# Doubled weight halves side by side in one tile, and projection units and x transposes in other slots

**Trace summary.** How to read it: one execution, slowest core, us unless ns; L and a number is a source line. 1 busy time by engine, 2 the same in 40 slices (tenths; PEclk the granted TensorE clock), 3 DMA queues, 4 the chain that set the end, 5 groups by cost and what they waited for, 6 DMA issues and landing times. The chain is left out here.

```text
span 2253.1 us, 59558 instructions
## 1 busy us (share of the span) xinstructions
PE 1973.7 (88%) x23772; PEld 1479.2 (66%) x23772; DVE 1431.2 (64%) x2966; ACT 1415.9 (63%) x2495; POOL 1504.6 (67%) x1383
## 2 busy tenths in 40 slices
PE   2789998989999888899989989998998899975998
PEld 2567676666666666667666666666666676643887
DVE  4456765666665655676666666666556666546997
ACT  2466766666666666676666666666666666643665
POOL 1566676667666776777666766676666766645786
PEclk7799999999999999999999999999999999987999
DMA  4332333323333323233333233333323233201110
GB/s 140 86 83 69 81 79 89 73 68 87 93 69 86 93 60 90 65 85 79 90 72 81 77 90 74 81 93 74 83 68 97 65 87 72 49 1 57 38 47 29
DMA packets 170025, 168.87 MB, mean 75 GB/s; under 512 B 88054, under 2 KB 110838, under 8 KB 169500
## 3 DMA queue, kind: packets, MB, share of 16 engines
q1 hardware_dynamic: 169708, 165.01, 29.3%
q0 software_dynamic: 48, 0.13, 0.1%
HBM read 63.33 MB, written 17.83 MB: 36 GB/s over the span
## 5 line engine op out<-in xcount | busy, mean ns | idle before, releaser
L596 POOL TENSOR_SCALAR probs<-probs,rinv 128x1024 f32<-128x1024 f32 x512 | 615.0, 1203 | 581.8 <-DVE rinv L913 579.0
L906 DVE CUSTOM_DVE_ANT_0 s_ps<-s_ps,mask_bias 128x1024 f32<-128x1024 f32 x512 | 629.9, 1230 | 402.1 <-PE s_ps L689 389.7
L844 ACT ACTIVATE probs<-s_ps,low 128x1024 f32<-128x1024 f32 x512 | 568.6, 1111 | 2.4 <-DVE low L906 2.4
L704 PE MATMUL m_ps<-pt,v_sb 128*64 128x512 f32 x2048 | 475.5, 607 | 0.9 <-DVE pt L875 0.9
L875 DVE COPY pt<-t_ps 128x512 f32<-128x512 f32 x512 | 350.2, 684 | 111.3 <-PE t_ps L672 99.2
L672 PEld LDWEIGHTS t_ps<-ident,probs 64*128 64x128 f32 x8192 | 327.9, 143 | 129.3 <-issue 121.0
L672 PE MATMUL t_ps<-ident,probs 64*128 64x64 f32 x8192 | 359.8, 228 | 22.4 <-DVE pt L875 18.1
L815 ACT ACTIVATE pt<-t_ps 128x512 f32<-128x512 f32 x512 | 305.9, 597 | 81.9 <-PE m_ps L704 54.8
L634 PE MATMUL m_ps<-ctx_hi,wk_hi 64*128 64x256 f32 x1024 | 178.6, 327 | 177.4 <-DMA wk_lo<-wk_lo 171.1
L704 PEld LDWEIGHTS m_ps<-pt,v_sb 128*64 128x64 f32 x2048 | 138.1, 139 | 271.7 <-issue 271.6
L794 ACT ACTIVATE unit_raw<-m_ps 128x512 f32<-128x512 f32 x192 | 114.7, 597 | 295.6 <-PE m_ps L634 295.6
(11 more groups left out here) (149 smaller groups left out, 4867.6 us busy)
## 6 DMA issues: line engine op xcount, KB each, us to landing
q_hi<-q_hi SPq DMA_DIRECT2D x128, 128.0 KB, 2.4
q_lo<-q_lo SPq DMA_DIRECT2D x128, 128.0 KB, 2.4
raw_w<-in_wq SPq DMA_DIRECT2D x32, 256.0 KB, 3.1
raw_w<-in_wk SPq DMA_DIRECT2D x32, 256.0 KB, 2.7
wq_hi<-wq_hi SPq DMA_DIRECT2D x64, 128.0 KB, 2.4
wq_lo<-wq_lo SPq DMA_DIRECT2D x64, 128.0 KB, 2.4
raw_in<-in_ctxT SPq DMA_DIRECT2D x32, 256.0 KB, 4.0
raw_w<-in_wv SPq DMA_DIRECT2D x32, 256.0 KB, 3.0
```

The lines of the kernel that those rows point to most:

```text
L596: pool.tensor_scalar(tile, tile, rinv[:, t:t + 1], 1.0, ALU.mult, ALU.mult).then_inc(normed, 1)
L704: last = pe.matmul(out, now[:, g, 2 * j + r], chunk, start=j == 0, stop=j == QT - 1)
L844: act.activation(probs[:, t % (2 * QT)], s_ps[:, t % 2], ACT.Exp, bias=low[:, t:t + 1], scale=-1.0, accum_out=rowsum[:, t:t + 1]).then_inc ...
L906: dve.tensor_tensor_reduce(out=tile, in0=tile, in1=bias, scale=1.0, scalar=LARGEST, op0=ALU.add, op1=ALU.min, accum_out=low[:, s:s + 1]).t ...
```

**Timings so far.**

- time, median of 3: 2249.96 us (2249.0 to 2253.41)
- profiled execution: 2255.51 us, span 2253.1 us
- busy: PE / DVE / ACT / POOL: 88% / 64% / 63% / 67%
- mean granted TensorE clock: 0.938
- copies of wk: 512 DMAs of 32 KB, 1.9 to 2.0 us to landing
- copies of wq and wv: 256 DMAs of 128 KB, 2.3 to 2.4 us to landing
- load of a row tile of x: 32 DMAs of 128 KB, 3.1 us to landing

**Task.**

```python
x = x + xattn(layernorm(x), ctx, mask, Wq, Wkv, Wout, b_out)   # (8,512,256), ctx (8,1024,256)
x = x + ffn(layernorm(x), ln1_g, ln1_b, w1, b1, ln2_g, ln2_b, w2, b2)
# xattn: q = x Wq^T; k, v = split(ctx Wkv^T); softmax(q k^T / 8 + mask) v; Wout and b_out
# ffn: layernorm, ternary w1 (256 -> 1024), gelu, layernorm, ternary w2 (1024 -> 256)
```

**Modification.** The hi and lo parts of wq, wk and wv, and of q, lie side by side in one tile, so that one DMA copies both: wq, wv and each half of q take 2 copies instead of 4, wk takes 4 instead of 16. Units change slots: v(0,0) comes to slot 0 of its own step, where v(1,0) had been in slot 15; v(0,1), v(0,2) and v(0,3) go to 5, 7 and 9, the first key unit of the next step from 9 to 11, and the output units from 11 and 12 to 12 and 15. The x transposes go from slot 6 to slot 14, and the store of the result to the end of the sync queue's body. POOL splits weights at the start of a slot, and wo in slot 1 instead of 15. The loop runs one step longer.

```diff
-UNITS = {0: ("v", 0, 1), 1: ("q", 0, 1), 3: ("k", 0, 2), 4: ("k", 0, 3), 5: ("v", 0, 2), 7: ("v", 0, 3),
-         8: ("q", 1, 0), 9: ("k", 1, 0), 11: ("o", -1, 0), 12: ("o", -1, 1), 13: ("k", 1, 1), 15: ("v", 1, 0)}
-X_UNIT = 6
+UNITS = {0: ("v", 0, 0), 1: ("q", 0, 1), 3: ("k", 0, 2), 4: ("k", 0, 3), 5: ("v", 0, 1), 7: ("v", 0, 2),
+         8: ("q", 1, 0), 9: ("v", 0, 3), 11: ("k", 1, 0), 12: ("o", -1, 0), 13: ("k", 1, 1), 15: ("o", -1, 1)}
+X_UNIT = 14
...
-JOBS = {0: [("us", -1, 0)], 2: [("wq", 1, 0)], 5: [("wk", 1, 0)], 8: [("us", -1, 1)], 10: [("wv", 1, 0)],
-        15: [("wo", 0, 0)]}
+WEIGHT_SPLITS = {1: ("wo", -1, 0), 2: ("wq", 1, 0), 5: ("wk", 1, 0), 10: ("wv", 1, 0)}
+VALUE_SPLITS = {0: ("us", -1, 0), 8: ("us", -1, 1)}
...
-    for n in range(-1, STEPS + 1):
+    for n in range(-1, STEPS + 2):
...
-        wk_hi, wk_lo = (sb(f"wk_{x}", [P, CHUNKS, QUAD * DH], F32R) for x in ("hi", "lo"))
+        wk_both = sb("wk_both", [P, HALVES, 2, DC, QUAD * DH], F32R)
+        wk_hi, wk_lo = wk_both[:, :, 0], wk_both[:, :, 1]
...
                 wait_step(sp, split[kind], at, 2, 4)
-                for w in (hi, lo):
-                    for t in range(HALVES):
-                        own, other = slice(t * DH, (t + 1) * DH), slice((1 - t) * DH, (2 - t) * DH)
-                        if kind != "wk":
-                            sp.dma_start(w[own, DC:CHUNKS].bitcast(F32), w[other, 0:DC].bitcast(F32))\
+                for t in range(HALVES):
+                    own, other = slice(t * DH, (t + 1) * DH), slice((1 - t) * DH, (2 - t) * DH)
+                    if kind != "wk":
+                        sp.dma_start(w[own, 1].bitcast(F32), w[other, 0].bitcast(F32))\
+                            .then_inc(doubled[kind], 16)
+                    else:
+                        to = w[own, 1].rearrange("p x c (a h d) -> p (x c a) h d", a=PAIR, h=2)
+                        src = w[other, 0].rearrange("p x c (a h d) -> p (x c a) h d", a=PAIR, h=2)
+                        for h in range(2):
+                            sp.dma_start(to[:, :, h].bitcast(F32), src[:, :, 1 - h].bitcast(F32))\
                                 .then_inc(doubled[kind], 16)
-                        else:
-                            to = w[own, DC:CHUNKS].rearrange("p c (a h d) -> p c a h d", a=PAIR, h=2)
-                            src = w[other, 0:DC].rearrange("p c (a h d) -> p c a h d", a=PAIR, h=2)
-                            for h in range(2):
-                                for c in range(DC):
-                                    sp.dma_start(to[:, c, :, h].bitcast(F32), src[:, c, :, 1 - h].bitcast(F32))\
-                                        .then_inc(doubled[kind], 16)
...
-                double_weights(at, "wq")
                 for kind, m in TILES_IN[RAW:2 * RAW]:
                     load_tile_in(at, kind, m)
+                double_weights(at, "wq")
                 load_weights(at, "wv", 1)
                 double_weights(at, "wk")
                 store_tile_of_y(at)
                 for kind, m in TILES_IN[2 * RAW:]:
                     load_tile_in(at, kind, m)
-                store_tile_of_xn(at)
                 double_queries(at, 1, 0)
                 load_weights(at, "wo", 0)
                 double_weights(at, "wv")
+                store_tile_of_xn(at)
```

More of the change, by code:

```diff
@@ L317, in attention_stage @@
         xn_hi, xn_lo = (sb(f"xn_{x}", [P, CHUNKS, TOKENS], F32R) for x in ("hi", "lo"))
-        wq_hi, wq_lo = (sb(f"wq_{x}", [P, CHUNKS, QUAD * DH], F32R) for x in ("hi", "lo"))
-        wk_hi, wk_lo = (sb(f"wk_{x}", [P, CHUNKS, QUAD * DH], F32R) for x in ("hi", "lo"))
-        wv_hi, wv_lo = (sb(f"wv_{x}", [P, CHUNKS, QUAD * DH], F32R) for x in ("hi", "lo"))
+        wq_both = sb("wq_both", [P, HALVES, 2, DC, QUAD * DH], F32R)
+        wq_hi, wq_lo = wq_both[:, :, 0], wq_both[:, :, 1]
+        wk_both = sb("wk_both", [P, HALVES, 2, DC, QUAD * DH], F32R)
+        wk_hi, wk_lo = wk_both[:, :, 0], wk_both[:, :, 1]
+        wv_both = sb("wv_both", [P, HALVES, 2, DC, QUAD * DH], F32R)
+        wv_hi, wv_lo = wv_both[:, :, 0], wv_both[:, :, 1]
         wo_hi, wo_lo = (sb(f"wo_{x}", [P, PAIR, D], F32R) for x in ("hi", "lo"))
-        q_hi, q_lo = (sb(f"q_{x}", [P, PAIR, 2, NQ], F32R) for x in ("hi", "lo"))
+        q_both = sb("q_both", [P, 2, PAIR, 2, NQ], F32R)
+        q_hi, q_lo = q_both[:, 0], q_both[:, 1]
         k_hi, k_lo = (sb(f"k_{x}", [P, QUAD, 512], F32R) for x in ("hi", "lo"))
@@ L415, in double_weights @@
                     return
-                hi, lo = {"wq": (wq_hi, wq_lo), "wk": (wk_hi, wk_lo), "wv": (wv_hi, wv_lo)}[kind]
+                w = {"wq": wq_both, "wk": wk_both, "wv": wv_both}[kind]
                 wait_step(sp, split[kind], at, 2, 4)
-                for w in (hi, lo):
-                    for t in range(HALVES):
-                        own, other = slice(t * DH, (t + 1) * DH), slice((1 - t) * DH, (2 - t) * DH)
-                        if kind != "wk":
-                            sp.dma_start(w[own, DC:CHUNKS].bitcast(F32), w[other, 0:DC].bitcast(F32))\
-                                .then_inc(doubled[kind], 16)
-                        else:
-                            to = w[own, DC:CHUNKS].rearrange("p c (a h d) -> p c a h d", a=PAIR, h=2)
-                            src = w[other, 0:DC].rearrange("p c (a h d) -> p c a h d", a=PAIR, h=2)
-                            for h in range(2):
-                                for c in range(DC):
-                                    sp.dma_start(to[:, c, :, h].bitcast(F32), src[:, c, :, 1 - h].bitcast(F32))\
-                                        .then_inc(doubled[kind], 16)
+                for t in range(HALVES):
[8 more added lines that the diff above has]
+                            sp.dma_start(to[:, :, h].bitcast(F32), src[:, :, 1 - h].bitcast(F32))\
+                                .then_inc(doubled[kind], 16)
             def load_tile_in(at, kind, m):
@@ L480, in double_queries @@
                 wait_step(sp, done["q"], at, PAIR, PAIR * dn + m + 1)
[L481 to L484, removed]
+                for t in range(HALVES):
+                    own, other = slice(t * DH, (t + 1) * DH), slice((1 - t) * DH, (2 - t) * DH)
+                    sp.dma_start(q_both[own, :, m, 1].bitcast(F32), q_both[other, :, m, 0].bitcast(F32))\
+                        .then_inc(q_copied[m], 16)
             def body(at):
                 b, q = at
+                if step(at) > STEPS:
+                    return
                 for kind, m in TILES_IN[:RAW]:
@@ L531, in operands @@
                 return u_raw[:, m], u_hi[:, m], u_lo[:, m]
-            hi, lo = {"wq": (wq_hi, wq_lo), "wk": (wk_hi, wk_lo), "wv": (wv_hi, wv_lo), "wo": (wo_hi, wo_lo)}[kind]
-            return raw_w[:, WEIGHTS.index(kind) % 2].rearrange("p (c n) -> p c n", c=DC), hi[:, 0:DC], lo[:, 0:DC]
+            hi, lo = {"wq": (wq_hi[:, 0], wq_lo[:, 0]), "wk": (wk_hi[:, 0], wk_lo[:, 0]),
+                      "wv": (wv_hi[:, 0], wv_lo[:, 0]), "wo": (wo_hi, wo_lo)}[kind]
+            return raw_w[:, WEIGHTS.index(kind) % 2].rearrange("p (c n) -> p c n", c=DC), hi[:], lo[:]
         def tile_operands(kind, m):
@@ L558, in _, with round_and_rest, split_weights, split_values @@
             pool.wait_ge(half_set, 1)
[L560 to L568, removed]
-                wait_step(pool, loaded[kind], at, 16, 16 * (dn + 1))
[L570 to L577, removed]
+            def round_and_rest(at, kind, dn, m):
+                src, hi, lo = operands((kind, dn, m))
+                if is_first(at):
+                    wait_split(pool, at, kind, dn, 2 * m)
+                pool.tensor_scalar(hi, src, 1.0, 1.0, ALU.mult, ALU.mult).then_inc(split[kind], 1)
+                if not is_first(at):
+                    wait_split(pool, at, kind, dn, 2 * m + 1)
+                    pool.tensor_tensor(lo, src, hi.bitcast(F32), ALU.subtract).then_inc(split[kind], 1)
+            def split_weights(at, kind, dn, m):
+                wait_step(pool, loaded[kind], at, 16, 16 * (dn + 1))
+                reader = kind[1]
+                wait_step(pool, unit[reader], at, PER_QUAD[reader], PER_QUAD[reader] * dn)
+                round_and_rest(at, kind, dn, m)
+            def split_values(at, kind, dn, m):
+                wait_step(pool, u_ready, at, QUAD, QUAD * dn + 2 * (m + 1))
+                wait_step(pool, u_half_ready, at, QUAD, QUAD * dn + 2 * (m + 1))
+                pool.tensor_tensor(u_raw[:, m], u_raw[:, m], u_half[:], ALU.add).then_inc(u_summed, 1)
+                wait_step(pool, u_summed, at, PAIR, PAIR * dn + m + 1)
+                if m == 0:
+                    wait_step(pool, unit["o"], at, PER_QUAD["o"], PER_QUAD["o"] * dn)
+                round_and_rest(at, kind, dn, m)
             def body(at):
@@ L581, in body @@
                 for s in range(SLOTS):
+                    if s in WEIGHT_SPLITS and has_job(at, *WEIGHT_SPLITS[s][:2]):
```

(22 more changed lines are left out.)

**Outcome.** Faster: a run takes 9.4% less time than it did.

The changed kernel takes 2040.11 us (2033.67 to 2043.98 in 4 runs) against 2249.66 us (2249.0 to 2253.41 in 4 runs): a ratio of 0.9063, 95% interval 0.9037 to 0.9088. It is 209.6 us faster.

A forecast was written before the change was run, and what follows sets the result against it. TensorE was taken to set the pace in the attention stage. From 2250 us, less 171 of waits, less 75 of clock, plus 20 of new waiting gave 2024 us, between 1985 and 2080.

The forecast's parts named there:

- The main cause: TensorE's wait for the doubled wk at the next step's first key unit, slot 9, goes in every step: minus 171 us.
- either part alone nearly suffices: At the wk wait, four copies instead of sixteen, or the key unit in slot 11, would each almost remove it.
- price of 0.65 us per issue: On the sync queue, each wk copy descriptor takes about 0.65 us to issue, sixteen before the change.
- the 2.6 us that it gave: On the sync queue, issuing the four merged wk copies takes about 2.6 us.
- The clock: TensorE's lower clock after each wk wait goes with the wait: 75 us taken, from estimates of 54 to 98.
- The new wait: Sync queue loads the next x row late, behind the slot 15 store, so VectorE waits at slot 0: plus 20 us.
- The sync queue's wait, once per batch, for the store of the x tile: Once per batch the sync queue waits for that store to land before loading xn; within the 20 us.

**Why the prediction was right, and where its reason was not.**

**The main cause.** The kernel is faster because TensorE no longer waits in every step for the doubled wk: 32 waits, 171.1 us, fell to one of 1.5 us, and the clock lost behind them came back. The sixteen small copies of wk held the sync queue for 11.2 us in each step, and TensorE reached the key unit before they had landed. With the merged copies alone, in the old slots and the old order, the kernel took 2011.65 us, so the fewer copies carry the whole gain by themselves. With the units moved and wk still copied by sixteen DMAs it took 2058.64 us, and the wait was gone from the steps there too, by a margin of under 2 us in the step looked at. The prediction had said that either part alone nearly suffices, and both runs bear it out. Its price of 0.65 us per issue was that of the second eight copies (5.16 us); over all sixteen it was 0.70 us. The four merged ones took 2.68 us, near the 2.6 us that it gave, so nothing hung on this.

**The clock.** The prediction gave 75 us to the clock that falls after each wait. The same matmuls took 67.3 us less, 1906.4 after 1973.7. The granted clock was 0.61 in the 4.3 us after one such wait, mostly its lower level of 1.2 GHz, and in the middle of the attention stage it is 0.99 after the change, where it had been 0.95. With the merged copies alone the same matmuls took 75.9 us less (1897.8), so 75 was right for the removed wait, and the full change gave some 8 us of it back. Why it did is open: its profiled run was the slowest of its four, with a mean clock of 0.976 where the others had 0.977 to 0.980, so a part can be spread between executions.

**The new wait: wrong cause, and a size that came near by luck.** The prediction set 20 us against the gain because the sync queue, which now waits for the x tile in slot 15, would load the next row of x too late for VectorE. New idle time of TensorE came to 26.7 us, but not for that. This is the step of the prediction that failed. The load is issued later, as it said, but in the attention's steps from 160 us on still 2.8 to 5.7 us before VectorE's statistics of that row, and it took 2.7 us (median) to landing. VectorE's waits for the row grew only from 7.3 to 12.8 us, seven of them, up to 1.35 us, in steps that take tiles, and with the statistics a slot later, which takes all but 7.4 us at the very start away, the kernel took 2040.76 us, no less than the full change. The sync queue's wait, once per batch, for the store of the x tile did come (7 waits, 10.4 us), but ScalarE waited no longer than before for the tiles loaded behind it (17.2 us after 17.1, nearly all at the start).

In its place TensorE waits for VectorE's copies of the transposes: 45.0 us after 18.1. The growth has two parts.

The smaller part is shown by a run. POOL now gets three splits in slots 0 to 2 (the attention output, wo, wq) and works without a pause through slot 6 (1033.93 to 1056.2 us in the step looked at); it was busy in 5.00 of the 5.00 us from 1044 to 1049. VectorE waits in slot 4 of each of the 32 steps for POOL's `x_rstd`, the factor that the normalisation of x needs, 40.3 us in all (before the change 5.1 us in 9 waits), and then its normalisation runs beside POOL's next instruction and takes 1151 instead of 397 ns (medians). The copy of the transposes behind it is late. In the step behind each step that takes tiles TensorE waits 1.13 us for it, 7.9 us in all. With that normalisation moved to slot 8 these waits were gone, the instruction took 395 ns, and the kernel took 2026.77 us, 13 us less.

The Trainium skill, "SBUF — State Buffer", section "Who interferes with whom", states that VectorE and GpSimd share one pair of ports to SBUF, that instructions such as `tensor_scalar` can enter a mode that needs it, and that the one that comes second is blocked until the first has ended. This case's trace agrees in that the normalisation, 0.40 us when it is alone, ended 0.15 us after the POOL instruction that ran beside it.

The larger part, 31.9 us where it had been 12.7, stands in the one step in four that takes the tiles of the next batch, where VectorE makes the low parts of the tiles before it copies the transposes. It did not change when the normalisation was moved (31.9 us), and with the merged copies alone it was 9.6 us. So it comes from the moved units or the new orders, and not from POOL's `x_rstd`.

**What stays open.** The full change is 28.5 us slower than the merged copies alone, and the run with the later normalisation takes back 13 of them. The rest stands mostly in the step that takes the next batch's tiles. From one statistics of x to the next, such a step took 57.8 us with the full change, 56.6 with the later normalisation and 54.4 with the copies alone. In the same steps VectorE's `ctx_lo`, the low part of a context tile, took 1326 ns (median) with the full change, 1306 with the later normalisation, 886 with the copies alone and 684 before. A busy POOL beside it would explain that as well, but no run took it away alone. Late tiles are a second candidate: ScalarE waited 19.3 us for context tiles with the full change and 9.6 with the copies alone. No run put the old order of the sync queue back by itself.

**The sum.** 2250 less 171, less 75, plus 20 gave 2024; measured terms are less 171.1, less 67.3 and plus 26.7, which is 2038 from 2249.66, near the 2040.11 measured. The miss of 16 us lies mostly in the clock (8) and in the new idle time (7).

**What to carry to other kernels.**

Where one wait ends last in every step, look at the queue that feeds it: many small copies cost their issue time in series (0.70 us each here), and laying their sources side by side so that a quarter of the copies does the same shortened 11.2 us to 2.7. A change that bundles such a repair with moves of other work should be tried part by part: here the repair alone was 28.5 us better than the bundle. When splits of work are moved on an engine that is 70% busy, see which slots it is behind in, and who asks it for a small result just there; and look at the rare steps with extra work, where most of the new waiting stood here.

**What was not expected of the hardware.**

VectorE's instruction on 128x256 elements in SBUF took 395 to 397 ns in median in the kernel before, with the merged copies alone and with the later normalisation. It took 1151 ns in the full change, where a POOL instruction was already running in the steps looked at, almost three times as long. The larger copies landed later here: the merged copies of wk (128 KB) took 3.2 us to landing in median where those of 32 KB took 1.9 to 2.0, and those of wq, 256 KB instead of 128, took 4.8 instead of 2.4. Fewer copies shortened the issue, not the flight.
